# Layer 0's feed-forward pass: where the two leading tiles of a stripe get their statistics and parameters, and the order of its loads

**Trace summary.** The page is one execution under the profiler, slowest core; times in us unless marked ns, Lnnn a source line. Parts: engine busy times, 40 slices in busy tenths (PEclk is TensorE's granted clock), DMA queues, the critical chain, the costliest instruction groups (busy, mean ns, idle before and its releaser), DMA issues.

```text
span 2681.6 us, 47859 instructions; the slowest of 8 cores (2668.7 to 2681.6 us)
## 1 busy us (share of the span) xinstructions
PE 2553.5 (95%) x16352; PEld 1266.5 (47%) x16352; DVE 1307.0 (49%) x2245; ACT 1138.2 (42%) x1855; POOL 615.5 (23%) x1017
## 2 busy tenths in 40 slices
PE   6999999988999898999999999999999999999998
PEld 3555555543444443555555555444444444444443
DVE  2555555565666543677767776432323232323222
ACT  3444444444554553777777775212121211112110
POOL 2222222223555541123222331310101010000000
PEclk9999999998999998999999999999999999999999
DMA  9445555544464534454455434710101120111101
GB/s 191 103 111 134 123 130 134 131 106 129 146 164 144 158 126 119 111 131 120 117 131 142 129 106 153 255 68 32 71 25 71 40 74 29 71 48 48 48 16 48
DMA packets 99290, 283.80 MB, mean 106 GB/s; under 512 B 9904, under 2 KB 40848, under 8 KB 98864
## 3 DMA queue, kind: packets, MB, share of 16 engines
q0 software_dynamic: 55040, 129.51, 20.2%
q1 hardware_dynamic: 44016, 151.23, 18.3%
HBM read 239.29 MB, written 85.98 MB: 121 GB/s over the span
## 4 chain that ended last, share of the span: by engine, by line
PE 78%; DMA 5%; issue 4%; DVE 4%; POOL 4%; DVEq 3%; ACT 2%; SPq 0%; ACTq 0%; POOLq 0%
PE p_pg L2042 23%; PE p_pd L2080 12%; PE p_pj L499 7%; PE p_pj L1469 6%; PE p_pj L520 4%; PE p_pj L601 4%; PE p_pj L1480 4%; PE p_pj L1493 3%; PE p_pj L226 2%; DMA p_wv<-l0a_wvT 2%; PE p_pj L980 2%; POOL c_xt L328 2%; DMA c_xl<-xmid 1%; PE p_pj L953 1%; PE p_psc L1523 1%
## 5 line engine op out<-in xcount | busy, mean ns | idle before, releaser
L2042 PE MATMUL p_pg<-p_xnT,p_wg 128*128 128x512 bf16 x1440 | 341.5, 380 | 5.8 <-ACT p_sl L2002 4.5
L2042 PE MATMUL p_pg<-p_xnT,p_wu 128*128 128x512 bf16 x1440 | 340.2, 379 | 0.0
L2080 PE MATMUL p_pd<-p_wd,p_hact 128*128 128x512 bf16 x1536 | 336.2, 379 | 0.0
L2019 DVE TENSOR_TENSOR p_hact<-p_pg,p_sl 128x512 bf16<-128x512 f32 x180 | 124.4, 691 | 426.8 <-PE p_pg L2042 413.9
L2002 ACT ACTIVATE p_sl<-p_pg 128x512 f32<-128x512 f32 x180 | 107.3, 597 | 491.2 <-PE p_pg L2042 491.2
L189 POOL TENSOR_SCALAR c_ve<-c_mvo 128x1 f32<-128x1 f32 x128 | 54.8, 428 | 1059.8 <-DVE c_mvo L271 1059.0
L178 DVE BATCH_NORM_STATS2 c_sti<-c_xl 128x6 f32<-128x512 f32 x252 | 161.2, 681 | 198.9 <-DMA c_xl<-x_in 102.3
L1469 PE MATMUL p_pj<-p_xnT,p_wqkv 128*128 128x512 bf16 x1024 | 233.9, 383 | 4.6 <-DVE p_out L1153 4.6
L2080 PEld LDWEIGHTS p_pd<-p_wd,p_hact 128*128 128x128 bf16 x1536 | 149.1, 98 | 174.6
L2042 PEld LDWEIGHTS p_pg<-p_xnT,p_wg 128*128 128x128 bf16 x1440 | 141.1, 98 | 177.1 <-issue 8.4
L2042 PEld LDWEIGHTS p_pg<-p_xnT,p_wu 128*128 128x128 bf16 x1440 | 140.9, 98 | 170.0 <-issue 0.2
(11 more groups left out here) (128 smaller groups left out, 4117.0 us busy)
## 6 DMA issues: line engine op xcount, KB each, us to landing
xmid<-c_xt POOLq DMA_DIRECT2D x96, 512.0 KB, 3.5
c_xl<-xmid SPq DMA_DIRECT2D x96, 512.0 KB, 4.9
c_xt<-xmid SPq DMA_DIRECT2D x96, 512.0 KB, 4.0
c_xt<-x_in SPq DMA_DIRECT2D x34, 512.0 KB, 4.5
p_swp<-p_raw SPq DMA_DIRECT2D x128, 128.0 KB, 3.6
y<-c_xt POOLq DMA_DIRECT2D x32, 512.0 KB, 3.0
c_xl<-x_in SPq DMA_DIRECT2D x30, 512.0 KB, 6.3
wg<-l1f_wgT POOLq DMA_DIRECT2D x4, 1536.0 KB, 22.9
```

The source lines that it names most:

```text
L2019: e.tensor_tensor(self.hact[hc], self.pg[(2 * hc + 1) % 4], self.silu[hc % 2], ALU.mult).then_inc(self.s_ha, 1)
L2042: ins = e.matmul(bank, w[hc // 6][:, o:o + 128], self.xnT[:, c * 512:(c + 1) * 512], start=(c == 0), stop=(c == NCH - 1))
L2080: ins = e.matmul(self.pd[g % 3], self.hact[hc][:, t * 128:t * 128 + 128], self.wd[hc // 6][:, (hc % 6) * D + eh * 512: (hc % 6) * D + eh * ...
```

**Timings so far.**

| | before |
|---|---|
| time, median of 3 runs | 2683.01 us (2682.26 to 2809.66) |
| profiled execution: its own time | 2683.09 us |
| profiled execution: span of the slowest core | 2681.6 us (cores 2668.7 to 2681.6) |
| TensorE busy | 2553.5 us, 95% |
| VectorE busy | 1307.0 us, 49% |
| ScalarE busy | 1138.2 us, 42% |
| GpSimd busy | 615.5 us, 23% |
| granted TensorE clock, mean of a core | 0.981 to 0.983 |
| second pass on the slowest core (first r product to first q, k, v product of the third pass) | 593.3 to 1010.5 us |

**Computes.**

```python
def _L0_ffn_ref(x, W_r, W_k, W_v, mu_r, mu_k):
    x_prev = concatenate([zeros((B, 1, C)), x[:, :-1, :]], axis=1)
    xr = mu_r * x + (1.0 - mu_r) * x_prev
    xk = mu_k * x + (1.0 - mu_k) * x_prev
    r = sigmoid(einsum('btc,dc->btd', xr, W_r))
    k = einsum('btc,dc->btd', xk, W_k)
    return r * einsum('btc,dc->btd', square(relu(k)), W_v)

x = L0_attn_x                                    # [16, 2048, 1024]
x = x + _layernorm(_L0_attn_ref(_layernorm(x), ...))
x = x + _layernorm(_L0_ffn_ref(_layernorm(x), ...))     # the second pass
x = x + _layernorm(_L1_attn_ref(_layernorm(x), ...))
x = x + _layernorm(_L1_ffn_ref(_layernorm(x), ...))
```

**Patch.** In the second pass, the statistics, parameters and normalisation of tile n + 12 and the statistics and parameters of tile n + 13, the first two that stripe s + 1 transposes, move into stripe s; tile n + 13 is normalised in stripe s + 1 behind its second k group. On the SyncE queue the loads of x for stripe s + 1 stand in other places between the second reads. Stripe 0 keeps the order of tiles 8 to 11 on VectorE, GpSimd and ScalarE. TensorE's program is the same, and so is each computation.

```diff
--- before.py
+++ after.py
@@ -869,20 +869,23 @@
         e.dma_start(self.muk, self.cd["l0f_muk"]).then_inc(self.s_mu[1], 16)
 
     def sp(self, e):
-        for n in range(6, 10):
+        for n in range(6, 11):
             self.sp_x(e, n)
         for s in range(NSTRIPE):
-            n = 4 * s
+            n, more = 4 * s, s + 3 <= NSTRIPE + 1
             self.sp_x_again(e, n)
-            if s + 2 <= NSTRIPE + 1:
-                self.sp_x(e, n + 10)
-                self.sp_x(e, n + 11)
             self.sp_x_again(e, n + 1)
-            if s + 3 <= NSTRIPE + 1:
+            if s == 0:
+                self.sp_x(e, 11)
+            if more:
                 self.sp_x(e, n + 12)
                 self.sp_x(e, n + 13)
             self.sp_x_again(e, n + 2)
+            if more:
+                self.sp_x(e, n + 14)
             self.sp_x_again(e, n + 3)
+            if more:
+                self.sp_x(e, n + 15)
 
     def pool_weight(self, e, i):
 
@@ -900,19 +903,17 @@
         for t in (6, 7):
             self.pool_params_in(e, t)
         for s in range(NSTRIPE):
-            n, more = 4 * s, s + 2 <= NSTRIPE + 1
-            if more:
-                self.pool_params_in(e, n + 8)
-            if s >= 1:
+            n = 4 * s
+            if s == 0:
+                self.pool_params_in(e, 8)
+                self.pool_params_in(e, 9)
+            else:
                 self.pool_params_out(e, n - 1)
                 self.pool_out(e, n - 2)
-            if more:
-                self.pool_params_in(e, n + 9)
+            self.pool_params_in(e, n + 10)
             if s >= 1:
                 self.pool_out(e, n - 1)
-            if more:
-                self.pool_params_in(e, n + 10)
-                self.pool_params_in(e, n + 11)
+            self.pool_params_in(e, n + 11)
             if s == 0:
                 self.st.wait_ended(e, "pool", self.k)
             if s < 6:
@@ -922,8 +923,12 @@
             self.pool_params_out(e, n)
             self.pool_params_out(e, n + 1)
             self.pool_out(e, n)
+            if s + 1 < NSTRIPE:
+                self.pool_params_in(e, n + 12)
             self.pool_params_out(e, n + 2)
             self.pool_out(e, n + 1)
+            if s + 1 < NSTRIPE:
+                self.pool_params_in(e, n + 13)
         n = 4 * NSTRIPE
         self.pool_params_out(e, n - 1)
         self.pool_out(e, n - 2)
@@ -1056,12 +1061,11 @@
                 if s >= 1 and co == 2:
                     self.act_norm(e, n - 1)
                 if more and s >= 1 and co == 1:
-                    self.act_xn(e, n + 8)
+                    self.act_xn(e, n + 9)
                 if more and s >= 1 and co == 5:
                     self.act_x(e, n + 8)
             self.act_square(e, s, NCH - 1)
             if more and s >= 1:
-                self.act_xn(e, n + 9)
                 self.act_xn(e, n + 10)
             for t in range(1, TPS):
                 if s == 0:
@@ -1082,6 +1086,8 @@
                     self.act_x(e, n + 8 + t)
                 if t >= 2:
                     self.act_norm(e, n + t - 2)
+            if s + 1 < NSTRIPE:
+                self.act_xn(e, n + 12)
         self.act_norm(e, 4 * NSTRIPE - 2)
         self.act_norm(e, 4 * NSTRIPE - 1)
 
@@ -1177,24 +1183,25 @@
         self.dve_stats_in(e, 6)
         self.dve_stats_in(e, 7)
         for s in range(NSTRIPE):
-            nxt, more, n = s + 1 < NSTRIPE, s + 2 <= NSTRIPE + 1, 4 * s
-            if more:
-                self.dve_stats_in(e, n + 8)
+            nxt, n = s + 1 < NSTRIPE, 4 * s
+            if s == 0:
+                self.dve_stats_in(e, 8)
             if nxt:
                 self.dve_d(e, s + 1, 0, NCH)
                 self.dve_mix_r(e, s + 1, 0, 4)
-            if more:
-                self.dve_stats_in(e, n + 9)
+            self.dve_stats_in(e, n + (9 if s == 0 else 10))
             if nxt:
                 self.dve_mix_r(e, s + 1, 4, NCH)
             if s + 2 < NSTRIPE:
                 self.dve_carry(e, s + 2)
-            if more:
-                self.dve_stats_in(e, n + 10)
-                self.dve_stats_in(e, n + 11)
+            if s == 0:
+                self.dve_stats_in(e, 10)
+            self.dve_stats_in(e, n + 11)
             for t, c in enumerate((0, 4, 6, 8)):
                 if nxt and t < 3:
                     self.dve_mix_k(e, s + 1, c, (4, 6, 8)[t])
+                if nxt and t >= 2:
+                    self.dve_stats_in(e, n + 10 + t)
                 self.dve_out(e, n + t)
 class L1Attn(Flow):
```

**Effect.** Run time went down by 1.3%.

| | before | with the change |
|---|---|---|
| time, median | 2682.64 us (4 runs) | 2651.18 us (4 runs) |
| ratio to before | 1 | 0.987, 95% interval 0.9845 to 0.9895 |
| profiled execution: its own time, span of the slowest core | 2683.09, 2681.6 us | 2652.20, 2650.7 us |
| second pass, first r product to the third pass's first product, median of 8 cores | 413.5 us | 378.9 us |
| third pass, to the fourth pass's first product in its own PSUM banks (`p_pg`), median of 8 cores | 685.4 us | 686.4 us |

In every ratio the executions in which the cores of one die ran at a lower granted clock are left out; they explain the highest single times (2809.66 us before, 2860.71 us with the change).

The account below looks back on a forecast made before the run. The prediction took the second pass as bound by TensorE, which waits for tiles not yet normalised. 27.4 us of waits, less 3 staying, plus 3 of regained clock, gave about 27 us: 2683.0 to 2656 us, range 2644 to 2674.

Parts of the forecast that it names:

- 27.4 us of waits: Second pass, stripes 1 to 7: TensorE's waits for normalised tiles and evictions, 37.9 us less 10.5 us in stripe 0.
- the sum: Whole kernel: 27.4 - 3 + 3, about 27 us saved, from 2683.0 to 2656 us.
- 3 us as staying: Stripes 1 to 7: 3 us of waits remain, for the value product needing the last square and for a late third tile.
- 3 us coming back from slower clock: Second pass, matmuls behind some waits: 3 us of losses to a slower clock expected to be regained.
- one slowed block: TensorE around the 2.81 us wait: 16 matmuls took 5.30 us behind it and 3.62 us ahead of it.
- The typical wait of 2.81 us: TensorE at 833.03 us: the tile's normalisation begins only at 831.76, behind the last square, though the r block ended about 830.2.
- a late normalisation delays the next load into its buffer: Second pass: late normalisation frees the load buffer late, making the last tile's eviction wait; eviction waits counted 5.1 us.
- each buffer is refilled half a stripe earlier: Second pass, load buffers: normalising the first two tiles earlier was said to come with refills half a stripe earlier.
- The strongest way to slower: Second pass: delayed outputs and evictions cost TensorE 6 us in each of seven stripes, about 2698 us; no separate chance given.

**Why the prediction came out right, and where its reasons were off.**

In each of the seven stripes behind the first (stripes 1 to 7, four tiles of 128 tokens each) TensorE transposes four tiles for a later stripe; first to fourth tile below are these. ScalarE normalises them in the same program in which it takes relu and square of the k product's eight groups (k groups).

The main cause of the outcome: before, TensorE lost 27.3 us of idle time and 9.95 us of slower clock in stripes 1 to 7 of the second pass on the slowest core, and loses neither with the change. The change does it by two parts that need each other: the early work (statistics, parameters and normalisation of the leading tiles a stripe earlier) and the new queue order (the third and fourth tile's loads ahead of second reads of x that wait for stores). With the new queue order alone the second pass went from 413.5 to 406.2 us, with the early work alone to 406.6 us, with both to 378.9 us: 7.3 and 6.9 us apart, 34.6 us together.

- That 27.4 us of waits lie in stripes 1 to 7 and the change can take them was right: 27.3 us of idle time were measured in that stretch of the slowest core, and with the change no core of the eight has a wait there.
- Of these waits the sum kept 3 us as staying, at the last square and at a late third tile. None stayed. The last square was not a fixed point: it ended 5.2 us after the last k group before, and 1.95 us after it with the change, because ScalarE no longer stands 5.77 us at the first tile's parameters while relus and squares queue behind it.
- The sum had 3 us coming back from slower clock. This term was mis-sized. The same 1569 matmuls took 312.70 us at a mean granted clock of 0.97 and 302.75 us at 1.00, so 9.95 us. I had taken one slowed block, 1.7 us, and guessed how many came back, where busy time and clock over the seven stripes would have shown it. The two terms together, 3 us that did not stay and 7 us of clock, are 10 us on the slowest core, and both err to the same side; yet the whole came out only 5 us below the forecast, 2651.2 for 2656 us. That it stayed so near is in part luck. The waits were counted on the core that had lost most in this pass (417.2 us, against a median of 413.5 us before), and the core that ended last in the profiled execution with the change was another one, whose third pass took 695.4 us against a median of 686.4 us; why it took longer there is not known.
- The typical wait of 2.81 us was put down to the second tile's normalisation, which stands behind the last square. The order of events is right, the reason is not. With that normalisation put back there and the rest of the change kept, the wait before this tile was at most 0.8 us, and on the slowest core so it was with the second tile's statistics and parameters put back too. The wait was made earlier: the first tile's parameters reached ScalarE late, among the k groups, because VectorE took the statistics behind the last output of the stripe before (from 815.00 us, with the parameters ready at 821.17 us). That pushed the last square, and the normalisation behind it, back.
- That a late normalisation delays the next load into its buffer, and with it an eviction, is right, but the eviction that TensorE waited for was not the last tile's. ScalarE's program has the eviction of the second tile's transposes behind the normalisation of the fourth tile, and it is this one that came late (ScalarE stood 8.03 us at the fourth tile, and the r product behind waited 0.87 us, in the kernel with the second tile's normalisation put back).
- That each buffer is refilled half a stripe earlier was told as something that follows from the early work. It does not. With the early work and the old queue order, the third tile's load was issued 18.9 us into the stripe, behind a second read that waits for a store, and ScalarE stood 8.87 us for that tile instead of 5.77 us for the first. That order put back undoes 27.7 of the 34.6 us. My theory after the result made the same mistake again: it expected 303 to 312 us for stripes 1 to 7 of that kernel, and 333.0 us were measured.
- The strongest way to slower, that statistics ahead of the third and fourth outputs hold up the additions and banks and ScalarE's early normalisation holds up the next stripe, did not happen. TensorE never waited for an output in those stripes, and VectorE still waited 30.0 us for GpSimd's additions with the change (42.0 us before, both over stripes 1 to 7 of the slowest core), so the statistics went into time that it had. ScalarE did stand at the early normalisation (3.38 us until 834.58 in one stripe), but the instruction behind it had to wait 1.81 us more for TensorE, so nothing was held up there.

That ScalarE stands at an operand while later instructions that could run stay behind it is shown by its row: 5.77 us idle with finished k banks waiting. The Trainium skill, "TensorE: Matmul & The Clock Gate", section "Architectural detail: the array is 16× 32×32, not 1× 128×128", says that ScalarE's and VectorE's queues are strictly first in, first out; the trace agrees.

Of the change's parts, the early statistics and parameters of the first tile and the early loads carry most: with the second tile left where it was, 28.4 of 34.6 us remained. The early normalisation of the first tile carries nothing measurable: with it put back the second pass took 379.0 us. What the new queue order alone gained came about half from waits (24.1 to 20.1 us in the seven stripes, medians of the cores) and half from clock (312.7 to 309.2 us beside the waits). Not tried is a third way, ScalarE's normalisation of the first tile moved behind more k groups with the statistics left late.

**What to carry to other kernels.**

When an engine waits for a value, look at what stands behind that wait in its own program: the 2.8 us that TensorE waited were made by a stand of 5.8 us at another tile, some 10 us earlier; the trace names only the last releaser. A chain of load, statistics, parameters and normalisation is advanced only if every in-order queue on it is advanced, the one that issues the loads too; a load whose buffer is free gains nothing while it stands behind a read that waits for a store. Count lost clock by busy time over the whole stretch, beside the waits, and not by a sample of it.

**What the runs showed of the hardware.**

TensorE's clock fell behind waits of under 3 us. Granted clock on the slowest core before, in three stretches that begin where waits of 2.44, 2.81 and 2.81 us end, the third 1.2 us ahead of that (us, busy us, clock, DMA share, GB/s). Right before each wait 16 matmuls took 3.62 us, full speed:

```profile
689.50:695.00 5.50, 5.44 (x24) 0.69 0.91 333
833.00:839.00 6.00, 5.97 (x26) 0.72 0.74 248
881.00:889.00 8.00, 6.82 (x31) 0.79 0.81 242
```

Another wait of 2.81 us on this core, which ended at 784.24, was followed by 3.62 us for 16 matmuls, at a granted clock of 1.00 (784.2 to 790.0 us), the full speed of 2.4 GHz. So the length of the wait alone doesn't tell whether the clock goes down to 1.2 GHz for a while. With no wait left the granted clock was 1.00 over 302.75 us, on each of the eight cores with all eight busy.
